# Moving two of ScalarE's steps in a pipelined graph-attention stage: the exponentials ahead of the diagonal of maxima, the index copies a turn ahead

## The chip, the cores and the metric

The kernel runs on one core of one Trainium2 chip. The metric is the device time of one execution in microseconds, as the median of several runs. The kernel before took 4752.5 us (three runs, 4752.48 to 4753.97).

## What is computed

Four layers of a graph network run over 3125 nodes with 64 features and 103125 edges, which are sorted by their target node. The change lies in the first layer, an attention layer with 4 heads. Cut to what matters (normalisations and the three other layers left out):

```python
h = (x @ W_node).reshape(n, H, HD)                     # H = 4, HD = 16
attn = a_src_node[src] + a_dst_node[dst] + edge_attr @ W_edge
attn = where(attn >= 0, attn, 0.2 * attn)
attn_max = zeros((n, H)).at[dst].max(attn)             # maximum over a node's edges
attn = exp(attn - attn_max[dst])
attn_sum = zeros((n, H)).at[dst].add(attn)
msg = h[src] * (attn / (attn_sum[dst] + 1e-8))[:, :, None]
out = zeros((n, H, HD)).at[dst].add(msg)
```

## The kernel before

The attention stage (`attention_phase`, L506) cuts the edges into 202 tiles of 512 edges: 128 partitions, 4 edges on each. A tile goes through a chain of some 20 steps on all engines, and one tile is worked on by several engines at a time.

The order of the work is written out by hand. `pipeline` (L45) takes a list of pairs (lag, step) for one engine. In turn T the engine does the steps in the order of the list, each for tile T minus its lag. Ten turns are one iteration of a hardware loop (ring R = 10); the first twenty turns and the last few are unrolled. Engines run their turns independently and are held together by semaphores alone, so the turn numbers of two engines need not coincide in time. Below, turn D is VectorE's.

The steps that the change and the prediction touch, in the order of each engine's list:

- SyncE, L553: loads edge features and a window of target rows for a tile, ring of 10.
- GpSimd, `gather` (L568): for tile T waits for the index copy of T, for the messages of T-10 (`msg_ok`) and for the masked scores of T-10, then issues four indirect DMAs (L575) that fetch `s_rows`, the rows of the source nodes.
- VectorE (list at L678), turn D: `add_counts` of D-2 (L625, a matrix of edge counts), `exponent` of D-7 (L656, maximum minus score), `mask_maxima` of D-6 (L650), `attend` of D-2 (L611 to L618; waits for the rows of D-2), `merge` of D-4 (L638), `take_maxima` of D-5 (L645), `reduce` of D-3 (L631, a maximum over the tile's edges), `weigh` of D-7 (L661 and L663; waits for the exponentials of D-7 and writes the messages), `build` of D (L598, L601, four tensor_scalar of L604 on 16-bit numbers), `add` of D-8 (L671).
- ScalarE (list at L726), turn A: `take_index` of A (L688; waits until the rows of A-10 have landed), `evacuate` of A-3 (L707, L710, out of PSUM), `stack_maxima` of A-5 (L716, a diagonal from the maxima of `reduce`), `exponential` of A-9 (L723 Relu, L725 Exp), `source_rows` of A-2 (L696 four times, L701).
- TensorE (list at L801): transposes (`turn`, L740 to L750), `scatter` (L799), `count` (L758), `spread_maxima` (L791), `score_edges` (L767, L768), `window_maxima` (L785; waits for L716), `spread_window` (L734), `turn_masked` (L776). The products of `stay_awake` (L740) serve no result.

ScalarE's turn A does `stack_maxima` of the tile that VectorE reduces in its turn A-2, and `exponential` of the tile that VectorE weighs right after that reduction, in the same turn.

Of the kernel before, what the change touches and what calls it, by code (L numbers as in the profile page):

```python
# [39 lines left out]
def later(t, ring):  # L40

    return not (isinstance(t, int) and t < ring)


def pipeline(eng, n, stages, ring=4, windows=None, stop=None):  # L45

    def turn(i, q0):
        if windows and q0 == 0:
            windows.load(i)
        for lag, step in stages:
            q, borrow = (q0 - lag) % ring, (q0 - lag) // ring
            if windows:
                windows.place = windows.back + q0 - lag
            if isinstance(i, int):
                t = ring * i + q0 - lag  # L60
                if 0 <= t < n:
                    step(t, q, t // ring)
            else:
                step(ring * i + (q0 - lag), q, i + borrow)

    last = stop or (n - 1) // ring
    for t in range(2 * ring):
        turn(t // ring, t % ring)
    with eng.Fori(2, last) as i:
        for q0 in range(ring):  # L70
            turn(i, q0)
    for t in range(ring * last, n + max(lag for lag, _ in stages)):
        turn(t // ring, t % ring)
# [432 lines left out]
def attention_phase(nc, S, G, table0, tableA, edge_attr_16):  # L506
# [3 lines left out]
    R = 10  # L510
    assert S.NB * W <= 512
    with ExitStack() as ctx:
# [38 lines left out]
        with nc.Block() as block:  # L551
            @block.sync
            def _(sp):  # L553
                def load(t, q, i):
                    if later(t, R):
                        sp.wait_ge(turned, 2 * (t - R + 1))
                        sp.wait_ge(winbd_ok, t - R + 1)
                    elif isinstance(t, int) and t == 0:
                        sp.wait_ge(cleared, 1)
                    load_edges(sp, S, ea[q], ea_last, edge_attr_16, t, ea_in[q])  # L560
                    sp.dma_start(win[q][:, :], window_copy(tableA, window_base(sp, S, G, t))).then_inc(win_in[q], 16)
                pipeline(sp, S.T, [(0, load)], R)
# [119 lines left out]
            @block.scalar  # L682
            def _(act):
                def take_index(t, q, i):
                    if later(t, R):
                        act.wait_ge(rows_in[q], 16 * J * i)
                        act.sem_inc(indexing, 1)
                    act.copy(index[q][:, :], G.src_i[:, bass.ds(t * J, J)]).then_inc(index_ok, 1)  # L688

                def source_rows(t, q, i):  # L690

                    if later(t, 2):
                        act.wait_ge(src_ok, t - 1)
                        act.sem_inc(apart, 1)
                    for j in range(J):
                        ins = act.activation(away[q][:, j, :], G.iota_p[:, :], ACT.Abs, bias=G.src_neg[:, bass.ds(t, 1), j])  # L696
                    ins.then_inc(away_ok, 1)
                    if later(t, 2):
                        act.wait_ge(adj_mm, t - 1)
                    act.wait_ge(away_ok, t + 1)  # L700
                    act.activation(ohsrc[q][:, :, :], away[q][:, :, :], ACT.Relu, bias=1.0, scale=-1.0).then_inc(src_ok, 1)  # L701

                def evacuate(t, q, i):
                    if later(t, R):
                        act.wait_ge(spread, t - R + 1)
                    act.wait_ge(turned, 2 * (t + 1))
                    act.copy(ohT[q][:, :], ps_t[0:JW, 0:P]).then_inc(evac, 1)  # L707
                    if later(t, 2):
                        act.wait_ge(scored, t - 1)
                    act.copy(eaT[q][:, :], ps_t[0:J * 16, P:2 * P]).then_inc(evac, 1)  # L710

                def stack_maxima(t, q, i):
                    if later(t, 2):
                        act.wait_ge(maxima, t - 1)
                    act.wait_ge(mcol_ok, t + 1)
                    act.activation(mdiag[q][:, :], G.stack_id[0:H * W, :], ACT.Identity, scale=mcol[q][:, 0:1]).then_inc(mdiag_ok, 1)  # L716

                def exponential(t, q, i):
                    if later(t, 2):
                        act.wait_ge(summed, t - 1)  # L720
                    act.wait_ge(diff_ok, t + 1)

                    act.activation(arg[q][:, :, :], arg[q][:, :, :], ACT.Relu).then_inc(arg_ok, 1)  # L723
                    act.wait_ge(arg_ok, t + 1)
                    act.activation(msg[q][:, :, D:C0], arg[q][:, :, :], ACT.Exp, scale=-1.0).then_inc(exp_ok, 1)  # L725
                pipeline(act, S.T, [(0, take_index), (3, evacuate), (5, stack_maxima), (9, exponential), (2, source_rows)], R)  # L726

            @block.tensor
            def _(pe):
# [1238 lines left out]
```

## Time and profile before

| | us |
|---|---|
| median of three runs | 4752.5 |
| the profiled execution | 4746.4 |
| its span, first to last instruction | 4744.0 |
| attention stage: first gather to last `add` | 109 to 1294 |
| TensorE busy in the span | 3790.1 (80%) |
| VectorE busy | 3080.0 (65%) |
| GpSimd busy | 2869.5 (60%) |
| ScalarE busy | 1784.3 (38%) |

The shares are of the whole execution; the attention stage is a quarter of it. In this stage the same turn repeats, so the timeline of one turn and the waits between instructions say more than a mean. "Idle before" in a row is the time that an engine stood still ahead of the instruction, and the arrow names what released it; "issue" means that the profile shows no cause. Rows of back-to-back instructions on VectorE and ScalarE overlap by a little, so a next start is earlier than start plus duration.

### The profile page before, as it was taken

The page shows a single profiled execution, that of the slowest core. Times are in us where ns is not written, and L with a number is a line of the kernel's source. Part 1 is how long each engine was busy: PE and PEld are TensorE (multiplying, and loading weights), DVE is VectorE, ACT ScalarE, POOL GpSimd, SP SyncE. Part 2 cuts the span into 40 slices and gives each one's busy share as a digit, 9 for nine tenths or more (in the row PEclk, how much of TensorE's full clock was granted, in tenths as well). Part 3 has the DMA queues.
Part 4 walks back from the last instruction along what each step waited for, and adds up shares of the span by engine and source line. Part 5 has one row for each costly group of instructions (what it writes and reads, how often), then busy time and mean ns, then how long its engine had stood idle before and what let it go on. Part 6 is the DMA issues. An engine that isn't in the chain of part 4 may idle for free. (4 is left out here: it accounts for less than half of the span.)

```text
span 4744.0 us, 112637 instructions
## 1 busy us (share of the span) xinstructions
PE 3790.1 (80%) x31716; PEld 3277.2 (69%) x31716; DVE 3080.0 (65%) x9537; ACT 1784.3 (38%) x6130; POOL 2869.5 (60%) x3020
## 2 busy tenths in 40 slices
PE   2888888888768677777777888888878888888777
PEld 1666666666667566666656787888757887788667
DVE  5777777777765677777746655666445665556365
ACT  0555555555421445455313333333322333333220
POOL 0776666666400677777735777777717777777500
PEclk9898899999878899999967989898858888888779
DMA  1111111111100222222204444444423322323200
GB/s 30 35 32 30 30 30 30 30 30 30 25 1 4 65 70 70 71 71 71 70 23 131 126 127 123 123 127 125 122 65 88 87 85 85 86 84 87 61 1 9
DMA packets 372118, 307.17 MB, mean 65 GB/s; under 512 B 187487, under 2 KB 319563, under 8 KB 371933
## 3 DMA queue, kind: packets, MB, share of 16 engines
q0 software_dynamic: 95744, 148.65, 12.7%
q1 hardware_dynamic: 273154, 155.72, 11.5%
q8 instruction: 89, 1.46, 0.1%
q10 hardware_dynamic: 3034, 0.56, 0.1%
q14 instruction: 97, 0.79, 0.1%
HBM read 256.37 MB, written 48.27 MB: 64 GB/s over the span
## 5 line engine op out<-in xcount | busy, mean ns | idle before, releaser
L575 POOL DMA_INDIRECT s_rows<-table,s_index x808 | 790.1, 978 | 361.6 <-issue 292.8
L1076 PE MATMUL ps_p<-parts,adj 128*128 128x192 bf16 (+1 forms) x3750 | 333.9, 249 | 67.1 <-DVE parts L1154 64.4
L1076 PEld LDWEIGHTS ps_p<-parts,adj 128*128 128x128 fp8e4 x3750 | 320.9, 118 | 80.0 <-issue 40.9
L696 ACT ACTIVATE s_away<-iota_p,src_neg 128x128 f16<-128x128 f16 x808 | 257.8, 389 | 0.7
L758 PE MATMUL ps_counts<-s_ohkey,s_ohsrc 128*128 128x500 f16 x808 | 217.0, 393 | 50.4 <-issue 49.9
L604 DVE TENSOR_SCALAR s_ohkey<-iota_key,s_key 128x500 f16<-128x500 f16 x808 | 228.9, 344 | 0.0
L740 PE MATMUL ps_turned<-iota_key,iota_p 128*128 128x256 f16 x1212 | 195.1, 305 | 37.5 <-PEq L134 37.5
L716 ACT ACTIVATE s_mdiag<-stack_id,s_mcol 80x20 f32<-80x20 f32 x202 | 62.8, 311 | 424.0 <-DVE s_mcol L631 424.0
L1396 POOL DMA_INDIRECT e_rows0C<-table_c,e_index0C x136 | 129.0, 948 | 81.0 <-ACT e_index3C L1517 40.8
L740 PEld LDWEIGHTS ps_turned<-iota_key,iota_p 128*128 128x128 f16 x1212 | 132.6, 110 | 61.5 <-issue 37.6
L625 DVE TENSOR_TENSOR adj<-adj,ps_counts 128x500 f32 x202 | 134.5, 666 | 54.6 <-issue 52.5
L799 PEld LDWEIGHTS ps_sums<-s_oh,s_msg 128*69 128x69 f32 x1616 | 135.6, 156 | 34.6 <-DVE acc L671 27.1
L1396 POOL DMA_INDIRECT e_rows0B<-src_table,e_index0B x136 | 130.0, 956 | 41.9 <-issue 38.7
L1396 POOL DMA_INDIRECT e_rows3C<-table_c,e_index3C x136 | 129.6, 953 | 41.4 <-issue 39.3
L1396 POOL DMA_INDIRECT e_rows2B<-src_table,e_index2B x136 | 129.4, 951 | 41.4 <-issue 40.5
L1396 POOL DMA_INDIRECT e_rows2C<-table_c,e_index2C x136 | 129.2, 950 | 41.4 <-issue 41.1
L1396 POOL DMA_INDIRECT e_rows1B<-src_table,e_index1B x136 | 129.0, 948 | 41.4 <-issue 38.1
L1396 POOL DMA_INDIRECT e_rows3B<-src_table,e_index3B x136 | 128.6, 946 | 41.4 <-issue 40.5
L1396 POOL DMA_INDIRECT e_rows1C<-table_c,e_index1C x136 | 128.6, 945 | 41.4 <-issue 38.4
L1396 POOL DMA_INDIRECT e_rows4B<-src_table,e_index4B x132 | 125.6, 952 | 40.2 <-issue 37.5
L1396 POOL DMA_INDIRECT e_rows4C<-table_c,e_index4C x132 | 124.8, 945 | 40.2 <-issue 38.1
L799 PE MATMUL ps_sums<-s_oh,s_msg 128*69 128x20 f32 x1616 | 143.6, 225 | 4.2 <-DVE acc L671 1.3
(974 smaller groups left out, 13192.0 us busy)
## 6 DMA issues: line engine op xcount, KB each, us to landing
s_rows<-table,s_index POOLq DMA_INDIRECT x808
adj<-turned_counts SPq DMA_DIRECT2D x32, 312.5 KB
s_ea<-in_edge_attr_dram SPq DMA_DIRECT2D x201, 32.0 KB
e_ea0B<-in_edge_attr_dram SPq DMA_DIRECT2D x34, 128.0 KB
e_ea1B<-in_edge_attr_dram SPq DMA_DIRECT2D x34, 128.0 KB
e_ea2B<-in_edge_attr_dram SPq DMA_DIRECT2D x34, 128.0 KB
features<-e_featT_0B SPq DMA_DIRECT2D x34, 128.0 KB, 1.9
features<-e_featT_1B SPq DMA_DIRECT2D x34, 128.0 KB
```

Source lines behind the costliest of these rows:

```text
L575: pool.indirect_dma_start(rows[q][:, j, :], None, table0, bass.IndirectOffsetOnAxis(ap=index[q][:, j:j + 1], axis=0)).then_inc(rows_in[q], 16)
L604: ins = dve.tensor_scalar(ohkey[q][j][:, :], G.iota_key[:, :], key[:, bass.ds(t, 1), j], None, ALU.is_equal)
L625: dve.tensor_tensor(window, window, ps_a[:, 0:S.NB * W], ALU.add).then_inc(adj_ok, 1)
L696: ins = act.activation(away[q][:, j, :], G.iota_p[:, :], ACT.Abs, bias=G.src_neg[:, bass.ds(t, 1), j])
L716: act.activation(mdiag[q][:, :], G.stack_id[0:H * W, :], ACT.Identity, scale=mcol[q][:, 0:1]).then_inc(mdiag_ok, 1)
L740: pe.matmul(out, G.iota_p[:, :], G.iota_key[:, 0:columns], start=True, stop=True)
L758: ins = pe.matmul(ps_a[:, 0:S.NB * W], ohsrc[q][:, j, :], ohkey[q][j][:, :], start=(j == 0), stop=(j == J - 1))
L799: ins = pe.matmul(ps_w[0:C0 + 1, 0:W], msg[q][:, j, :], oh[q][:, j, :], start=(j == 0), stop=(j == J - 1))
L1076: ins = pe.matmul(ps[n % NPS][:, 0:n_cols], weights[:, b, m * P:(m + 1) * P], parts[(k - 1) % 2][:, b, 0:n_cols], start=(b == 0), stop=(b ...
L1396: pool.indirect_dma_start(rows[q][:, j, :], None, table, bass.IndirectOffsetOnAxis(ap=index[q][:, j:j + 1], axis=0)).then_inc(rows_in[q], 16)
```

## The change

Only the list of ScalarE's steps differs. With every lag but that of `take_index` raised by one, ScalarE's turn is renumbered: relative to the other steps, `take_index` handles a tile one turn sooner. In the list, `exponential` now stands ahead of `stack_maxima`. The same instructions are issued, and no semaphore, buffer or DMA is added or removed.

```diff
-                pipeline(act, S.T, [(0, take_index), (3, evacuate), (5, stack_maxima), (9, exponential), (2, source_rows)], R)
+                pipeline(act, S.T, [(0, take_index), (4, evacuate), (10, exponential), (6, stack_maxima), (3, source_rows)], R)
```

## Rows read from the trace of the kernel before

**Rows 1.** Busy time of twenty turns: window, length, PE, PEld, DVE, ACT, POOL, clock, DMA
```profile
579.35:695.37 116.02, 97.59 (x721) 74.97 (x720) 88.99 (x382) 60.18 (x222) 76.98 (x81) 0.91 0.15 30
```

**Rows 2.** Waits of VectorE, 120 to 1295 us: total us, times, longest
```profile
DVE ps_vector L661 <- ACT s_msg L725: 146.5, 185, 0.8
```

**Rows 3.** Timeline of one turn: start, duration, instruction, idle before and its releaser
```profile
601.22 0.18 ACT L688 COPY s_index<-src_i 128x4 int32 x1
601.29 0.67 DVE L625 TENSOR_TENSOR adj<-adj,ps_counts 128x500 f32 x1
601.88 0.16 DVE L656 TENSOR_TENSOR s_arg<-ps_spread,s_rows 128x16 f32<-128x16 f32 x1
602.04 0.16 DVE L611 TENSOR_TENSOR s_rows<-ps_scores,s_rows 128x16 f32<-128x16 f32 x1
...
603.40 0.67 DVE L631 TENSOR_REDUCE s_mcol<-ps_masked 80x1 f32<-80x512 f32 x1
604.17 0.31 ACT L716 ACTIVATE s_mdiag<-stack_id,s_mcol 80x20 f32<-80x20 f32 x1 [2.30 <-DVE s_mcol L631]
...
604.62 0.22 ACT L725 ACTIVATE s_msg<-s_arg 128x16 f32<-128x16 f32 x1
...
604.87 0.18 DVE L661 COPY ps_vector<-s_msg 128x16 f32<-128x16 f32 x1 [0.80 <-ACT s_msg L725]
...
605.65 1.12 DVE L604 TENSOR_SCALAR s_ohkey<-iota_key,s_key 128x500 f16<-128x500 f16 x4
...
606.77 0.67 DVE L625 TENSOR_TENSOR adj<-adj,ps_counts 128x500 f32 x1
```

**Rows 4.** Timeline of VectorE: first instruction after each of two loop ends
```profile
624.77 0.68 DVE L625 TENSOR_TENSOR adj<-adj,ps_counts 128x500 f32 x1 [1.26 <-issue]
...
684.26 0.68 DVE L625 TENSOR_TENSOR adj<-adj,ps_counts 128x500 f32 x1 [4.39 <-issue]
```

**Rows 5.** Timeline of GpSimd: gathers of tile 13, of a stretch, of the last tile
```profile
178.90 0.94 POOL L575 DMA_INDIRECT s_rows<-table,s_index  x1 [0.30 <-issue]
...
602.28 0.94 POOL L575 DMA_INDIRECT s_rows<-table,s_index  x1 [0.70 <-issue]
604.71 0.94 POOL L575 DMA_INDIRECT s_rows<-table,s_index  x1 [1.49 <-issue]
...
607.37 0.94 POOL L575 DMA_INDIRECT s_rows<-table,s_index  x1 [0.30 <-issue]
...
617.36 0.94 POOL L575 DMA_INDIRECT s_rows<-table,s_index  x1 [0.30 <-issue]
...
1255.16 0.94 POOL L575 DMA_INDIRECT s_rows<-table,s_index  x1 [0.56 <-issue]
```

**Rows 6.** Instructions of line 575: times, duration min/median/max in ns, first and last start
```profile
L575 POOL DMA_INDIRECT s_rows<-table,s_index x808: 938/944/1874, 109.1 to 1258.9; - x162
```

**Rows 7.** Timeline early in the stage: gathers, a tensor_scalar, scores that waited for rows
```profile
136.40 1.80 POOL L575 DMA_INDIRECT s_rows<-table,s_index  x1 [0.30 <-issue]
...
140.21 0.17 DVE L611 TENSOR_TENSOR s_rows<-ps_scores,s_rows 128x16 f32<-128x16 f32 x1 [2.15 <-DMA s_rows<-table,s_index]
...
142.26 1.37 POOL L575 DMA_INDIRECT s_rows<-table,s_index  x1 [0.30 <-issue]
142.40 1.11 DVE L604 TENSOR_SCALAR s_ohkey<-iota_key,s_key 128x500 f16<-128x500 f16 x4
...
145.11 0.17 DVE L611 TENSOR_TENSOR s_rows<-ps_scores,s_rows 128x16 f32<-128x16 f32 x1 [0.85 <-DMA s_rows<-table,s_index]
```

**Rows 8.** Timeline of TensorE and ScalarE around a stretch at low clock
```profile
604.63 0.20 PE L785 MATMUL ps_maxima<-s_mdiag,blockmask 80*4 80x20 f32 x2 [0.89 <-ACT s_mdiag L716]
...
608.59 0.26 ACT L707 COPY s_ohT<-ps_turned 80x128 f32<-80x128 f32 x1 [1.71 <-PE ps_turned L750]
...
610.48 0.21 PE L785 MATMUL ps_maxima<-s_mdiag,blockmask 80*4 80x20 f32 x2
...
614.48 0.39 PE L768 MATMUL ps_scores<-weights,s_eaT 64*128 64x16 f32 x2
```

## The prediction, made before the changed kernel ran

> **What bounds the kernel now.** I read the waits of VectorE first. In the attention stage its largest wait is the weighing of the messages on the exponentials: 146.5 us in 185 of the 201 turns that have it, 0.79 us each [rows 2]. The timeline of a turn shows how it comes about. ScalarE is idle for 2.30 us until the reduction on VectorE ends, does the diagonal, and only then the two exponential steps; VectorE, which reduced at 603.40, starts the weighing at 604.87 [rows 3]. The input of these exponentials was there long before: the subtraction (L656) ended at 602.04. Everything else on VectorE in that turn runs end to end, and the turn takes 606.77 - 601.29 = 5.48 us.
>
> Next the loop. Twenty turns take 116.0 us [rows 1]; 20 x 5.48 is 109.6, and VectorE's two loop ends in them stand still for 1.26 and 4.39 us [rows 4]. That makes 115.3, so VectorE sets the pace throughout. It is busy for only 89.0 of the 116.0 us, TensorE for 97.6, GpSimd for 77.0 [rows 1].
>
> GpSimd's share misleads. It issues eight gathers in 617.36 - 607.37 = 9.99 us when it waits for nothing, so a tile costs 5.00 us, with the fixed 0.30 between two gathers, which isn't counted as busy [rows 5]. Its real occupancy is 5.0 of 5.8 us. The gap of 0.70 ahead of a tile's first gather is its wait for the index copy: the copy ended at 601.40, the gather began at 602.28 [rows 3, 5].
>
> **The swap of exponential and diagonal.** ScalarE would run the 0.45 us of the two exponential steps in the 2.30 us in which it now stands still, from about 602.1 to 602.6, while VectorE needs them at 604.0: a cover of 1.4 us. The diagonal doesn't come later, as ScalarE is free again long before the reduction ends, and `source_rows` comes 0.45 us sooner. The exponentials now stand behind `evacuate` with nothing between, and `evacuate` waits for TensorE's transposes. In a turn at low clock these came 1.71 us late; the second copy ends near 609.0, the exponentials near 609.5 [rows 8]. The reduction of that turn ends at 603.40 + 5.48 + 0.67 = 609.55. So the cover is then used up, and not exceeded. The stall goes: 0.80 us a turn, or 0.88 with the overlap of 0.08 that unstalled neighbours show. VectorE's turn would fall to 4.6 to 4.7 us, twenty turns with their loop ends to 98 to 100 us. Over 201 turns that is 160 us, which no other engine lets through entirely.
>
> **The index copy a turn ahead.** Same instruction, 0.18 us, on an idle ScalarE: it costs nothing. GpSimd then no longer waits for the copy of tile T (start of VectorE's turn T-2, after the change T-3) but for the messages of T-10 in turn T-3; these are written by 605.65 - 601.29 - 0.88 = 3.5 us into that turn. With 0.88 to start, 5.0 for the four gathers and at most 2.0 to land (below) the rows are there 11.4 us after the turn's start, and the scores of T want them at 3 x 5.1 + 0.75 = 16.0: a lead of up to 4.6 us. This matters because of the loop ends: in VectorE's 4.39 us GpSimd can go on.
>
> **What is late next: GpSimd.** From the first gather of tile 13 to that of tile 201 there are now 1255.16 - 178.90 = 1076.3 us for 188 tiles [rows 5]. GpSimd's own time for them is 188 x 5.00 = 940 us. To this comes a pause of 1.49 - 0.30 = 1.19 us in the middle of one tile in twenty, nine times, 11 us. Its floor is thus 951 us, 5.06 a tile, above VectorE's 4.9 to 5.0 with its loop ends. The floor is close enough to VectorE's that I add 0.5 us for each of the nine long loop ends, whose 4.39 us is just what GpSimd's lead can cover: 5 us, an estimate from these rows.
>
> The unknown is the collision with L604. A gather takes 0.944 in the median, but 1.87 at most [rows 6]. One that began 0.14 us ahead of L604 took 1.37 and ended 0.12 after L604 did, another took 1.80 [rows 7]: 0.43 and 0.86 more, at most 0.93. Only one gather of a tile can be hit, as there is one L604 group a turn. Once VectorE waits for rows, the two are locked in phase. Rows land 2.01 us after the end of the last gather (140.21 - 138.20) or 1.48 (145.11 - 143.63) [rows 7]. The scores are followed by L604 after 605.65 - 602.04 - 0.88 = 2.73 us [rows 3]. The next tile's last gather begins 0.30 + 3 x 1.25 = 4.05 us after the end of this one's. So L604 would begin 0.16 to 0.69 us into that gather; the near end is the 1.37 of the row, while most gathers pay nothing. I take 0.15 us a tile, a third of the near price, since most rows are at the median, and keep 0 and 0.43 as the ordinary ends: 28 us, 0 to 81.
>
> The Trainium skill, SBUF — State Buffer, section "Who interferes with whom", states a rule that speaks against this change: VectorE in a two-port mode and GpSimd share a port pair, whoever issues first holds it for the whole instruction, and the other waits. The gather that ended 0.12 us after L604 agrees with it; the median of all gathers shows that a hit isn't the usual case here. If that rule caught the last gather of every tile for most of L604's 1.11 us, the result is the slower rival below.
>
> **Sum.** 951 + 5 + 28 = 984 us in place of 1076, 92 less. After the last gather some seven turns remain, in which VectorE alone counts: 7 x 0.80 = 6. The first 13 tiles are already at GpSimd's pace; I give them nothing. Together 98 us off. The profiled execution took 4746.4 us (span 4744.0), the median of the runs is 4752.5; taken off that, 4654.
>
> **TensorE.** Where it doesn't wait it goes from L785 at 610.48 to the end of L768 at 614.87, 4.4 us, so it keeps up with 5.1. A turn at low clock takes 610.48 - 604.63 = 5.85 [rows 8]; the clock is 0.91 on average, so these are the minority, and the 0.89 us that TensorE now waits at L785 and the 1.4 us of cover take up the difference. A gap in TensorE's work gets shorter, which could change how often the clock falls; no row here prices that, and it would have to be most of the turns to matter.
>
> **The rivals.**
> 1. GpSimd meets no collisions and hides every loop end: 951 + 0, so 125 + 6 off, and up to 6 more in the first tiles: 4615 to 4625. For it: a median gather of 0.944 [rows 6]. Against it: the phase lock.
> 2. The lock sits at the near end, 0.43 to 0.50 a tile: 951 + 81 to 94, so 31 to 44 off, 6 more at the tail: 4702 to 4716. For it: the two early tiles with a wait for rows had last gathers of 1.80 and 1.37 [rows 7].
> 3. The stall only moves: exponentials behind `evacuate` wait for TensorE in most turns, as in the low-clock turn, and L661 goes on waiting. 4744 to 4762. Against it: ScalarE idle for 2.30 us in ordinary turns.
> 4. Slower: the lock holds at 0.86 to 0.93. Place: the last gather of each tile. 188 x (5.06 + 0.86) = 1113, 37 more than now, 6 back at the tail: 4784, to 4797 at 0.93. It decides from 5.72 - 5.06 = 0.66 a tile on. Against it: it needs one landing time that stays within some tenths, tile after tile.
>
> **How the numbers follow.** Chances: forecast 0.60, rival 1 0.10, rival 2 0.14, rival 3 0.07, rival 4 0.09. The range of 4614 to 4716 takes in the forecast and the first two rivals, 0.84, and so both ordinary ends of the collision. What can be told from no change is about 0.2%, 9.5 us; so faster 0.84, same 0.07, slower 0.09.
>
> **What would show it.** Right: the wait at L661 is gone or under 0.1 us; VectorE waits at L611 for the DMA of `s_rows` in many turns, up to some 0.5 us each; GpSimd's tiles follow each other at 5.0 to 5.3 us with gaps of 0.30; twenty turns take 102 to 107 us; ScalarE's exponentials stand between L710 and L716. The index step is right if no gap ahead of a tile names L688. Wrong in the first step: a wait at L661 or at L723 that remains. Wrong in the second: no wait at L611 and turns of 4.7 us, or something else at the end of the turn, TensorE's transposes first. Rivals 2 and 4 would show last gathers of 1.4 or 1.8 us in most tiles. The prediction fails altogether if the turn stays at 5.4 us or more.

## The result, and the profile after

The changed kernel takes 4614.35 us (median of four runs, 4610.06 to 4615.06), the kernel before beside it 4753.24 (four runs): a ratio of 0.9706 [0.9689, 0.9723], 139 us less. The forecast was 98 us less. The direction and the stall that goes were right. The size was not: the measured time lies 0.35 us inside the low edge of the range and just below the 4615 to 4625 us of rival 1.

In the profiled execution of the changed kernel (4614.84 us, span 4612.4) the attention stage holds the whole gain. Its last `add` (L671) ends 140.9 us sooner, at 1153.3 instead of 1294.2. Three stretches add up to that: the first gather of tile 13 to that of tile 201 takes 942.6 us instead of 1076.3 (133.6 less), the tail from there to the last `add` 30.9 instead of 39.0 (8.1 less), and the gathers up to tile 13 come 0.8 later. What runs behind the stage has the same code in every run below and takes 3450 to 3464 us; differences of that size in the whole time are not of the stage.

The busy times of twenty turns, in the columns of [rows 1] (window, length, PE, PEld, DVE, ACT, POOL, clock, DMA), show the same work in 100.8 us instead of 116.0. VectorE is busy for 88.98 us, as before to the hundredth, because two differences cancel: L604 takes longer (below), and the weighing overlaps again with the instruction ahead of it. TensorE's 97.59 became 89.00, with a granted clock of 0.97 in the window instead of 0.91.

```profile
578.52:679.30 100.78, 89.00 (x728) 71.52 (x728) 88.98 (x381) 59.07 (x221) 76.10 (x82) 0.97 0.18 34
```

The waits of VectorE from 120 to 1160 us (what waited, for whom: total us, times, longest) answer to [rows 2]. The weighing (L661) waits in 25 turns for 16.3 us in all; over the same stage of the kernel before these were 201 waits and 159.3 us (185 of them, 146.5 us, stand in the view of [rows 2]; the other 16 are put down to "issue"). The two loop ends of VectorE's hardware loop ("issue") are now the largest entry. The rows are waited for (L611) seven times, the last of them at 192 us.

```profile
DVE adj L625 <- issue: 52.6, 20, 4.4
DVE s_mrep L645 <- DVE maxima L638: 32.0, 193, 0.2
DVE ps_vector L661 <- ACT s_msg L725: 16.3, 25, 1.2
DVE s_rows L611 <- DMA s_rows<-table,s_index: 10.2, 7, 3.0
```

The timeline of one turn (start, duration, instruction, idle before and its releaser) answers to [rows 3]. The Relu and the Exp run at 598.62 and 598.87, ahead of the reduction at 599.36. The weighing follows the reduction at 599.96 with no idle time, and the diagonal (L716) now waits for the reduction alone, for 1.12 us that cost nobody anything. The turn is 601.93 - 597.25 = 4.68 us long.

```profile
597.25 0.67 DVE L625 TENSOR_TENSOR adj<-adj,ps_counts 128x500 f32 x1
...
598.62 0.22 ACT L723 ACTIVATE s_arg<-s_arg 128x16 f32<-128x16 f32 x1
...
598.87 0.22 ACT L725 ACTIVATE s_msg<-s_arg 128x16 f32<-128x16 f32 x1
...
599.36 0.67 DVE L631 TENSOR_REDUCE s_mcol<-ps_masked 80x1 f32<-80x512 f32 x1
...
599.96 0.15 DVE L661 COPY ps_vector<-s_msg 128x16 f32<-128x16 f32 x1
...
600.21 0.31 ACT L716 ACTIVATE s_mdiag<-stack_id,s_mcol 80x20 f32<-80x20 f32 x1 [1.12 <-DVE s_mcol L631]
600.35 0.94 POOL L575 DMA_INDIRECT s_rows<-table,s_index  x1 [0.30 <-issue]
...
600.72 1.21 DVE L604 TENSOR_SCALAR s_ohkey<-iota_key,s_key 128x500 f16<-128x500 f16 x4
601.93 0.66 DVE L625 TENSOR_TENSOR adj<-adj,ps_counts 128x500 f32 x1
```

The 25 turns with a wait at L661 are turns at low clock, as [rows 8] led one to expect: in the 5 us ahead of each of these waits the mean granted clock is 0.50 to 0.94, in the other turns 0.98 on average (1 is TensorE's upper level of 2.4 GHz, 0.5 its lower of 1.2). The copies of `evacuate` wait for TensorE's transposes, and the exponentials stand behind them.

```profile
628.08 0.26 ACT L707 COPY s_ohT<-ps_turned 80x128 f32<-80x128 f32 x1 [2.32 <-PE ps_turned L750]
...
628.64 0.22 ACT L725 ACTIVATE s_msg<-s_arg 128x16 f32<-128x16 f32 x1
...
628.89 0.18 DVE L661 COPY ps_vector<-s_msg 128x16 f32<-128x16 f32 x1 [0.74 <-ACT s_msg L725]
```

VectorE's loop ends stay what they were in [rows 4]:

```profile
620.46 0.68 DVE L625 TENSOR_TENSOR adj<-adj,ps_counts 128x500 f32 x1 [4.41 <-issue]
...
669.74 0.68 DVE L625 TENSOR_TENSOR adj<-adj,ps_counts 128x500 f32 x1 [1.26 <-issue]
```

GpSimd's gathers, against [rows 5] and [rows 6]: first those of tiles 13 and 201 in the timeline, then its waits from 120 to 1160 us.

```profile
179.72 0.95 POOL L575 DMA_INDIRECT s_rows<-table,s_index  x1 [0.30 <-issue]
...
1122.35 0.94 POOL L575 DMA_INDIRECT s_rows<-table,s_index  x1 [0.30 <-issue]
```
```profile
POOL s_rows L575 <- issue: 214.2, 703, 0.3
POOL s_rows L575 <- DVE s_msg L663: 23.8, 78, 0.3
POOL s_rows L575 <- ACT s_index L688: 4.3, 14, 0.3
```

No wait is longer than the 0.3 us that lies between two gathers anyway. GpSimd never stands still from tile 13 on, and a tile costs 942.6 / 188 = 5.01 us, its floor of 5.00 and next to nothing more. Yet VectorE has no wait for its rows after 192 us. Both engines are at their limit: twenty turns of VectorE take 100.7 to 101.7 us, twenty tiles of GpSimd 100.3.

The collision that the prediction put on GpSimd is found on VectorE. Instructions by line from 231 to 1090 us (times | busy us, mean ns | idle before and what ended it), the kernel before first:

```profile
L575 POOL DMA_INDIRECT s_rows<-table,s_index x600 | 583.0, 972 | 278.0 <-issue 223.0 <-ACT s_index L688 55.0
...
L604 DVE TENSOR_SCALAR s_ohkey<-iota_key,s_key 128x500 f16<-128x500 f16 x593 | 167.7, 344 | 0.0
```

and the changed kernel:

```profile
L575 POOL DMA_INDIRECT s_rows<-table,s_index x687 | 651.2, 948 | 209.4 <-issue 181.9 <-DVE s_msg L663 22.9 <-ACT s_index L688 3.0
...
L604 DVE TENSOR_SCALAR s_ohkey<-iota_key,s_key 128x500 f16<-128x500 f16 x680 | 206.2, 364 | 0.0
```

A gather takes 948 ns instead of 972, close to the undisturbed 944. A tensor_scalar of L604 takes 364 instead of 344, or 0.08 us more for the four of a turn.

### The profile page after: what moved, and what is told of

Same layout as the page of the kernel before. It is cut to its first block and busy times, and to the rows that moved or that the text cites. A ratio compares the mean times of both kernels' runs of the same rounds, so it can differ in the third digit from the quotient of the medians.

```text
span 4612.4 us, 112637 instructions
## 1 busy us (share of the span) xinstructions
PE 3732.0 (81%) x31716; PEld 3264.1 (71%) x31716; DVE 3073.9 (67%) x9537; ACT 1775.1 (38%) x6130; POOL 2852.1 (62%) x3020
## 5 line engine op out<-in xcount | busy, mean ns | idle before, releaser
L575 POOL DMA_INDIRECT s_rows<-table,s_index x808 | 772.3, 956 | 246.9 <-issue 215.8
L758 PE MATMUL ps_counts<-s_ohkey,s_ohsrc 128*128 128x500 f16 x808 | 214.4, 389 | 41.5 <-issue 41.0
L604 DVE TENSOR_SCALAR s_ohkey<-iota_key,s_key 128x500 f16<-128x500 f16 x808 | 243.5, 362 | 0.0
L740 PE MATMUL ps_turned<-iota_key,iota_p 128*128 128x256 f16 x1212 | 178.9, 288 | 37.4 <-PEq L134 37.4
L625 DVE TENSOR_TENSOR adj<-adj,ps_counts 128x500 f32 x202 | 134.0, 663 | 53.4 <-issue 52.6
L716 ACT ACTIVATE s_mdiag<-stack_id,s_mcol 80x20 f32<-80x20 f32 x202 | 62.6, 310 | 207.8 <-DVE s_mcol L631 207.7
L758 PEld LDWEIGHTS ps_counts<-s_ohkey,s_ohsrc 128*128 128x128 f16 x808 | 72.6, 107 | 94.7 <-issue 52.2
```

Of the source, the lines that this page charges most:

```text
L575: pool.indirect_dma_start(rows[q][:, j, :], None, table0, bass.IndirectOffsetOnAxis(ap=index[q][:, j:j + 1], axis=0)).then_inc(rows_in[q], 16)
L604: ins = dve.tensor_scalar(ohkey[q][j][:, :], G.iota_key[:, :], key[:, bass.ds(t, 1), j], None, ALU.is_equal)
L625: dve.tensor_tensor(window, window, ps_a[:, 0:S.NB * W], ALU.add).then_inc(adj_ok, 1)
L740: pe.matmul(out, G.iota_p[:, :], G.iota_key[:, 0:columns], start=True, stop=True)
L758: ins = pe.matmul(ps_a[:, 0:S.NB * W], ohsrc[q][:, j, :], ohkey[q][j][:, :], start=(j == 0), stop=(j == J - 1))
```

## The experiments

Two theories stood against each other on why the stage takes 100.7 us for twenty turns. By V, VectorE's own turn and loop ends set the pace, and GpSimd happens to fit in. By G, GpSimd sets it, directly or through what its gathers take from VectorE. Before that it had to be told which of the two edits gave the gain.

**The swap alone.** The index copy stays in its old turn.

```diff
-pipeline(act, S.T, [(0, take_index), (4, evacuate), (10, exponential), (6, stack_maxima), (3, source_rows)], R)
+pipeline(act, S.T, [(0, take_index), (3, evacuate), (9, exponential), (5, stack_maxima), (2, source_rows)], R)
```

> Only the swap: exponential ahead of the diagonal, index copy where it was. Theory V (VectorE's own turn sets the pace once the stall is gone; GpSimd has lead enough either way): as the changed kernel, 4605 to 4625 us, VectorE's ordinary turn 4.6 to 4.75 us, no waits at L611 in the middle of the stage. Theory G (the forecast: GpSimd's gathers set the pace and the earlier index copy covers the loop ends): 4640 to 4670 us, with gaps on GpSimd that end at the index copy and waits at L611 after the long loop ends.

Measured: 4615.55 us (4613.41 to 4618.95), ratio to the kernel before 0.9712 [0.9696, 0.9728], the same as the whole change. The waits of VectorE are those of the changed kernel too:

```profile
DVE adj L625 <- issue: 50.6, 19, 4.4
...
DVE ps_vector L661 <- ACT s_msg L725: 17.4, 25, 1.2
DVE s_rows L611 <- DMA s_rows<-table,s_index: 9.7, 8, 2.5
```

**The index copy alone.** The lags of the change, with the exponentials behind the diagonal again.

```diff
-pipeline(act, S.T, [(0, take_index), (4, evacuate), (10, exponential), (6, stack_maxima), (3, source_rows)], R)
+pipeline(act, S.T, [(0, take_index), (4, evacuate), (6, stack_maxima), (10, exponential), (3, source_rows)], R)
```

> Only the index copy a turn ahead; diagonal before exponential as in the kernel before. Theories V and G: no change, 4745 to 4760 us, the wait of 0.8 us at L661 stays in every turn, and GpSimd's gap ahead of a tile ends with the messages of ten tiles earlier instead of the index copy. A third theory, that the index copy alone carries part of the gain: 4700 us or less.

Measured: 4752.68 us, ratio 0.9994 [0.9984, 1.0003]. The wait on the exponentials is whole, and GpSimd, which could now go a turn further ahead, waits for the messages (L663) where it waited for the index copy. It runs up to 23.0 us ahead of the scores that need its rows, where it was 17 to 21.6 ahead in the kernel before. More lead buys nothing when the lead is there.

```profile
DVE ps_vector L661 <- ACT s_msg L725: 139.7, 175, 0.8
DVE adj L625 <- issue: 48.8, 17, 4.4
```

So the swap carries the gain and the index copy none of it.

**The exponentials ahead of `evacuate` too.** This takes away the 25 waits of the turns at low clock. If VectorE set the pace alone, their 16 us would come off.

```diff
-pipeline(act, S.T, [(0, take_index), (4, evacuate), (10, exponential), (6, stack_maxima), (3, source_rows)], R)
+pipeline(act, S.T, [(0, take_index), (10, exponential), (4, evacuate), (6, stack_maxima), (3, source_rows)], R)
```

> As the changed kernel, but ScalarE does the exponentials ahead of the two copies out of PSUM as well. In the changed kernel 25 turns still wait at L661, 16 us in all, where the exponentials stand behind copies that wait for TensorE at low clock. Theory V: these waits go, 4595 to 4608 us. Theory G: VectorE's waits don't matter, 4610 to 4618 us. Rival: the copies come 0.45 us later, TensorE's scores and transposes with them, and the next turn pays: 4618 to 4635 us.

Measured: 4616.44 us (4604.29 to 4619.76), ratio 0.9715 [0.9699, 0.9731], no different from the changed kernel. The profiled execution was the fastest of its four, 4604.29 us, but its stage ends at 1151.4 us, only 1.9 ahead of the changed kernel's. The waits of VectorE show what became of the 15 us that left L661: half is now waited for the rows (17.8 us instead of 10.2), through the whole stage and not only at its start, and a third for TensorE's counts (5.5 instead of 0.8).

```profile
DVE s_rows L611 <- DMA s_rows<-table,s_index: 17.8, 19, 2.5
DVE adj L625 <- PE ps_counts L758: 5.5, 8, 1.3
...
DVE ps_vector L661 <- ACT s_msg L725: 1.2, 3, 0.6
```

GpSimd stands right behind VectorE, and in turns at low clock TensorE does too: what VectorE saves beyond the changed kernel, it waits for one or the other.

**More work for VectorE.** Two small copies a turn ahead of `mask_maxima` (L650), whose result nobody reads.

```diff
                 def mask_maxima(t, q, i):
+                    for c in (192, 224):
+                        dve.tensor_copy(ps_v[:, c:c + W], G.window[:, :])
                     dve.wait_ge(mspread, t + 1)
```

> As the changed kernel, with two small copies more on VectorE in every turn (20 columns each into unused PSUM columns, ahead of L650), some 0.08 to 0.11 us each between neighbours. Theory V: the stage grows by all of it, 201 x 0.16 to 0.22 = 32 to 44 us, 4646 to 4660 us. Theory G: GpSimd's 5.0 us a tile covers it, 4612 to 4625 us, and waits at L611 get shorter.

Measured: 4685.61 us (4684.92 to 4685.94), ratio 0.9858 [0.9841, 0.9874], 71 us more than the changed kernel, well above what either theory gave. From turn 20 to turn 200 it is 68.6 us more. The copies themselves take 0.16 us a turn, 28.9 us, the low end of what theory V gave. L604 gives back 12.1 of that: GpSimd now has time to spare, and a tensor_scalar takes 347 ns instead of the 364 of the changed kernel. An ordinary turn, between loop ends, thus grew by only 0.10 us, to a mean of 4.85 from 4.75. Most of the rest is in the loop ends, which neither theory counted: 97.6 us in 19 over the whole stage instead of 52.6 in 20 (the view below ends at 1160 us, ahead of the last of them).

```profile
DVE adj L625 <- issue: 95.3, 18, 7.3
...
DVE ps_vector L663 <- ACT s_msg L727: 16.9, 26, 0.9
DVE s_rows L611 <- DMA s_rows<-table,s_index: 9.2, 6, 3.1
```

That VectorE's work adds to the time speaks for V, but 45 us of it is another effect.

**Three gathers instead of four.** GpSimd issues three of a tile's four; SyncE fetches the rows of the fourth edge with a plain DMA of fixed rows, so a quarter of the messages is made from wrong rows. VectorE's work is the same.

```diff
                     # SyncE, beside the window of target rows
+                    if later(t, R):
+                        sp.wait_ge(msg_ok, t - R + 1)
+                    sp.dma_start(rows[q][:, J - 1, :], table0[0:P, :]).then_inc(win_in[q], 16)
...
                     # GpSimd
-                    for j in range(J):
+                    for j in range(J - 1):
```

> As the changed kernel, but GpSimd gathers the source rows of three of a partition's four edges; the fourth comes by a plain DMA of SyncE from fixed rows, so a quarter of the messages is made from the wrong rows. GpSimd's floor falls from 5.0 to 3.75 us a tile. Theory V (in the changed kernel VectorE's own turn, with its loop ends and with what TensorE at low clock does to it, sets the pace): only the waits for rows at the start go and L604 is hit a little less, 4593 to 4610 us. Theory G (GpSimd sets the pace): the whole distance to VectorE's bare turn of 4.6 to 4.7 us with loop ends is gained, 4570 to 4590 us.

Measured: 4581.39 us (4575.33 to 4584.61), ratio 0.9635 [0.9619, 0.9651], 33 us less than the changed kernel. Some 13 of them come in the first twenty turns (93.5 us instead of 106.2), which in the changed kernel hold its row waits, 10.2 us. The other 180 turns take 890.3 us instead of 909.2. There was no row wait to remove in these; what has gone is the lengthening of L604, by the means below 4 x 23 ns x 180 = 17 of the 19 us, and 4 us of waits at L661, against some 2 us that other steps take longer. Instructions by line from 231 to 1090 us, as above:

```profile
L578 POOL DMA_INDIRECT s_rows<-table,s_index x523 | 551.5, 1054 | 308.1 <-DVE s_msg L666 181.5 <-issue 126.4 <-ACT s_index L691 0.3
...
L607 DVE TENSOR_SCALAR s_ohkey<-iota_key,s_key 128x500 f16<-128x500 f16 x696 | 194.7, 341 | 0.0
```

Now it is GpSimd that waits, 1054 ns a gather, with 181.5 us of idle time to take that from, while L604 is at 341. Twenty turns of VectorE take 99.0 us: that is its own bound. The time falls in G's interval by number, but G's picture of VectorE kept waiting for rows isn't what the trace shows. V's turn, taken alone, is right to within 3 us in 101, but its price for GpSimd, nothing, is not.

**Three gathers, and the exponentials ahead of `evacuate`.** With GpSimd out of the way, do the turns at low clock cost anything?

> As the run with three gathers (a quarter of the messages from wrong rows), with the exponentials ahead of the copies out of PSUM as well. The run with that order and four gathers showed no wait at L661 to speak of, but 19 waits for rows at L611, and was no faster. If GpSimd held it back, as those waits say: 4575 to 4592 us, some 15 below the run with three gathers alone. If the order itself gives nothing: the same as that run, within 6 us.

Measured: 4579.61 us, ratio 0.9630 [0.9614, 0.9646], the same as with three gathers alone. L661 waits 1.2 us in all, and twenty turns still take 99.0. VectorE waits for TensorE's counts (L758) instead, in 11 turns for 7.0 us; ahead of nine of these waits the mean granted clock of 5 us is 0.58 or 0.59. In such a turn TensorE is late with what comes next as well, so this order of ScalarE's steps is worth nothing that the runs can tell, with GpSimd's fourth gather or without it.

**One copy instead of two.** Is the loop end longer by VectorE's time or by the number of instructions? One wider copy of 100 columns, a turn of much the same length.

```diff
                 def mask_maxima(t, q, i):
+                    dve.tensor_copy(ps_v[:, 192:292], G.ident[:, 0:100])
                     dve.wait_ge(mspread, t + 1)
```

> As the changed kernel, with one copy more on VectorE in every turn (100 columns into unused PSUM columns) in place of the two of 20 columns of the run before, for about the same time, some 0.16 us between neighbours. In that run the loop ends stood still for 3.9 and 7.0 us by turns in place of 1.25 and 4.4. If a loop end is priced by the number of VectorE's instructions in an iteration (10 more here, 20 there): 2.6 and 5.7 us, 4640 to 4658 us in all. If it is priced by time on VectorE: 3.9 and 7.0 as there, 4675 to 4690 us. If neither: 1.25 and 4.4, 4620 to 4635 us.

Measured: 4687.97 us (4676.02 to 4689.56), ratio 0.9852 [0.9832, 0.9873], the mean ordinary turn 4.86 us, the loop ends 3.8 to 4.1 and 6.9 to 7.2 us, as with two copies. That is what a price by VectorE's time gave; a step that comes with the first added instruction would give it too, and the next run separates the two. Timeline of VectorE, first instruction after two loop ends:

```profile
545.09 0.68 DVE L625 TENSOR_TENSOR adj<-adj,ps_counts 128x500 f32 x1 [7.10 <-issue]
...
598.30 0.68 DVE L625 TENSOR_TENSOR adj<-adj,ps_counts 128x500 f32 x1 [4.10 <-issue]
```

**A wider copy, and no instruction more.** The copy of L614 takes 128 columns instead of 16.

```diff
-        v_score = [ps_v[:, c:c + J * H].rearrange("p (j h) -> p j h", h=H) for c in (64, 96)] * (R // 2)
+        v_wide = [ps_v[:, c:c + J * 32].rearrange("p (j h) -> p j h", h=32) for c in (192, 320)] * (R // 2)
+        v_score = [v[:, :, 28:32] for v in v_wide]
...
-                    dve.tensor_copy(v_score[q], rows[q][:, :, D:C0]).then_inc(raised, 1)
+                    dve.tensor_copy(v_wide[q], rows[q][:, :, D - 28:C0]).then_inc(raised, 1)
```

> As the changed kernel, with VectorE's copy of the scores (L614) widened from 16 to 128 columns: longer by some 0.1 us between neighbours, and no instruction more. If the loop ends of 3.9 and 7.0 us in the two runs before came from the added instruction: loop ends stay at 1.25 and 4.4 us, and the stage grows by at most 201 x 0.12 = 24 us, 4620 to 4640 us. If they came from VectorE's time: 3 to 4 and 6 to 7 us, 4650 to 4680 us.

Measured: 4628.02 us (4622.85 to 4634.93), ratio 0.9725 [0.9705, 0.9744]. The loop ends are the old ones:

```profile
522.15 0.68 DVE L626 TENSOR_TENSOR adj<-adj,ps_counts 128x500 f32 x1 [4.33 <-issue]
...
571.78 0.68 DVE L626 TENSOR_TENSOR adj<-adj,ps_counts 128x500 f32 x1 [1.23 <-issue]
```

The wider copy itself takes 0.12 us a turn more, close to the 0.16 of the one or two added copies, and leaves the loop ends alone. So it is an instruction more in each turn that goes with loop ends some 2.7 us longer, and one does it as much as two; that they would grow at a length between 0.12 and 0.16 us was not excluded, only made unlikely. This run holds a second reading, in the instructions by line from 231 to 1090 us:

```profile
L576 POOL DMA_INDIRECT s_rows<-table,s_index x670 | 655.8, 979 | 204.3 <-issue 201.6 <-DVE s_msg L664 2.1 <-ACT s_index L689 0.6
...
L605 DVE TENSOR_SCALAR s_ohkey<-iota_key,s_key 128x500 f16<-128x500 f16 x670 | 193.6, 350 | 0.0
```

GpSimd is as saturated as in the changed kernel (no wait above 0.3 us), and yet here it pays for the collisions: 979 - 948 = 31 ns a gather, 0.12 us a tile, while a tensor_scalar costs 14 ns less. The tile takes 5.13 us. A longer step some 2.5 us ahead of L604 in VectorE's turn was enough to change who waits.

No version that does the whole computation was faster than the changed kernel by more than the runs scatter.

## Why the prediction was right, and where it failed

**The stall (right).** The cover of 1.4 us was there. In ordinary turns the 0.80 us at L661 are gone, the turn fell from 5.48 to a median of 4.73 between loop ends, against 4.6 to 4.7 in the forecast (4.59 in the run with three gathers, where L604 is hardly disturbed), and the experiment with the swap alone shows that this is the whole gain. From turn 20 to turn 200, 909.2 us instead of 1042.3, the waits at L661 are 131.6 us less; the overlap that the weighing regains (15.0) and the longer L604 (14.9) cancel. In turns at low clock the cover was not just used up but exceeded: 25 turns, 16.3 us. Removing these waits too gave nothing, with four gathers or with three.

**The index copy (no cost, as forecast, and no use).** It was argued that it mattered for the loop ends, with a lead of up to 4.6 us of GpSimd on VectorE. The lead was miscounted by two turns: `attend` of tile T stands in VectorE's turn T + 2, and in the kernel before GpSimd was already up to 17 to 21.6 us ahead. In the changed kernel the lead is 1.5 to 2.5 us in many of the first twenty turns and grows to 9 to 14 at the end of the stage. Without the index step the time is the same.

**What is late next (half right).** GpSimd was to be the bound, with VectorE close behind. GpSimd is indeed saturated at 5.01 us a tile. But VectorE's 99.0 us of its own for twenty turns, 100.7 to 101.7 with L604's collisions, are level with it, and it is VectorE that comes last in the middle of the stage: it has no wait for rows there, and the wait at L611 in many turns that was to show the step isn't found. Three gathers instead of four take off 33 us in all, so GpSimd's share in the time is real: some 13 at the start, where rows are late, and 19 later, mostly on VectorE.

**The sum above GpSimd's floor (the step that failed).** 940 + 11 + 5 + 28 = 984 us was forecast for the 188 tiles, 942.6 measured. The 940 was right: 752 gathers of the median 0.944 us with their median gap of 0.305 make 939.2. The three terms put on it were not, and they are nearly all of the miss:

| term | forecast us | measured us |
|---|---|---|
| collision with L604, 0.15 a tile | 28 | 3.6 of gather time above 0.944 |
| pause inside one tile in twenty | 11 | none: the 752 gaps have a mean of 0.305 |
| allowance for long loop ends | 5 | none, as above |
| tail | 6 off | 8.1 off |

The collision happens, in most turns. Groups of four tensor_scalars that took over 1.15 us rose from 22 to 133, of 202. VectorE pays for it, with the 14.9 us of L604 above. The prediction had read early rows in which the gather waited [rows 7] and drew the price from them; it charged it to GpSimd and did not ask which of the two pays once both are at their limit. And a cost on VectorE doesn't add to GpSimd's sum. The pause of 1.49 us [rows 5] was taken for a fixed cost of GpSimd's loop. It isn't: in each of the four runs where GpSimd waits at most 0.3 us for anyone (the changed kernel, the swap alone, the exponentials ahead of `evacuate`, the wider copy) no gap above 0.32 is left between 200 and 1080 us, and in the kernel before and with the index copy alone, where GpSimd waits for others up to 5.5 us, gaps of 1.4 to 1.5 us are there, inside every twentieth tile. With three gathers a tile, where it also waits up to 5.5 us, they are 0.5 to 0.65 us and come inside every 29th tile, so they don't keep step with the loop of ten turns. A gap seen in an engine that has time to spare was added to the floor of an engine that has none. Where the pause comes from, and why it goes, stays open.

**The rivals.** Rival 1 (no collisions on GpSimd, every loop end hidden, 4615 to 4625) comes within 0.7 us of the time, 4614.35 in the runs, and it is right that GpSimd meets next to no collisions. It still kept the pause of 11 us in its floor, left out that VectorE pays for the collisions, and took GpSimd alone for the bound. Its 5.06 us a tile make 101.2 for twenty, and that this is the pace which VectorE kept (100.7 to 101.7) is luck. It had a chance of 0.10, held down by "the phase lock". There was no lock, as VectorE doesn't wait for rows after the start. Rivals 2 and 4 needed last gathers of 1.4 or 1.8 us in most tiles; after tile 13 only 21 of the gathers took 1.0 us or more, 128 before. Rival 3 shows only in the 25 turns at low clock.

**The rule cited.** The Trainium skill, SBUF — State Buffer, section "Who interferes with whom", has the one of GpSimd and VectorE in a two-port mode that issues first hold the shared ports for its whole instruction while the other waits. The prediction took the gather of [rows 7] that ended 0.12 us after L604 as agreeing. It doesn't: that gather began first, by 0.14 us, and yet it was the one that waited, 1.37 us long, while L604 took an undisturbed 1.11. That either side can lose is what the runs show: 364 ns on L604 with 948 on the gathers, or 341 with 1054. How long the loser waits is less plain. In the timeline of the kernel before, a gather that began 0.02 us ahead of L604 ran undisturbed, and the group of L604 took 1.29 instead of 1.12:

```profile
611.12 0.94 POOL L575 DMA_INDIRECT s_rows<-table,s_index  x1 [0.30 <-issue]
611.14 1.29 DVE L604 TENSOR_SCALAR s_ohkey<-iota_key,s_key 128x500 f16<-128x500 f16 x4
```

VectorE's loss of 0.17 is far from the 0.94 of the whole gather. By the rule as it stands it would be the whole; here the measurement decides. The forecast's slower rival, built on a hold for the whole of a group, was not met.

## What to carry to other kernels

When a stall is taken out, cost the next engine by its floor (here the steady gathers with their fixed gap, 5.00 us a tile, exact to 0.3%), and be slow to add pauses to it that were seen while it had time to spare. For a contended resource, ask which side pays before adding the price to a sum: what an engine with slack loses costs nothing, and what it takes from the other engine belongs to that engine's turn. A copy or an early start that gives an engine a longer lead is worth nothing when the trace shows that its lead is long already; count the lead from the row of the consumer, not from turn numbers.

## What the runs showed of the hardware that was not expected

- Who waits in the collision of the indirect gathers (L575) with the 16-bit tensor_scalars (L604) differs between the runs, by the mean ns of a tensor_scalar and of a gather: in the changed kernel mostly VectorE (364 and 948 ns), with a copy of 128 columns in VectorE's turn more on GpSimd's side (350 and 979), with three gathers GpSimd almost alone (341 and 1054). The offset of the two starts does not decide it by itself: gathers that began 0.63 to 0.68 us into a group of L604 took 1.26 to 1.31 us beside an undisturbed group of 1.12 in the run with three gathers, and 0.94 beside a group of 1.21 to 1.25 in the changed kernel. What does decide it stays open.
- One more VectorE instruction a turn, ten in an iteration of the hardware loop, goes with loop ends of 3.8 to 4.1 and 6.9 to 7.3 us instead of 1.25 and 4.4, and two do the same. Over the stage that is 45 us with two copies, more than the 28.9 that the copies themselves take in 180 turns. The Trainium skill, Runtime: NRT & Kernel Launch, section "Instruction fetch mechanics", says that instructions are brought in by blocks and that a taken branch to code that isn't held makes the engine wait for it; a step that is the same for one and two instructions agrees with blocks, but no run here shows the fetch itself, and fewer instructions than in the changed kernel were not tried.
- TensorE's granted clock from 231 to 1090 us is 0.95 in the changed kernel and 0.91 before. Its work is packed more closely in the shorter turns, 760.4 us busy of 859 instead of 725.7:

```profile
231.00:1090.00 859.00, 760.43 (x6135) 610.33 (x6133) 756.35 (x3235) 503.06 (x1871) 649.95 (x687) 0.95 0.18 35
```
